# Two of the last turn's jobs rearranged: mirror copies shared with VectorE, layer-norm statistics from VectorE's statistics instruction, last store in two pieces

### What does this kernel compute?

```
# x: (8, 2048, 64) f32, adj: (8, 2048, 2048) f32, U: (2048, 16)
Ws  = 0.5 * (adj + swapaxes(adj, -1, -2))
A   = sigmoid(U @ U.T)
K   = Ws * A[None, :, :]
deg = maximum(K.sum(axis=-1), 1e-12)
d   = rsqrt(deg)
K   = K * d[:, :, None] * d[:, None, :]
y   = w_scale * einsum('bnm,bmc->bnc', K, x)
out = layernorm(x + y, axis=-1, eps=1e-5)     # mean and variance over the 64 channels
```

### What does the change do?

Three things change, all in the last turn. Of the seven mirrors the second, fourth and sixth (512 columns each) are copied and summed by VectorE, with a semaphore of their own. In the layer norm of each half, the sum, the mean, the squares and their sum give way to eight statistics instructions, one for each node tile of 64 channels, each of which gives count, mean and sum of squared deviations of the even and of the odd channels; six short instructions on 8 columns put the two sets together. The centring subtraction stays, but nothing that leads to the deviation waits for it. The last scaling of the second half is done in two pieces of 256 columns, and each is stored by a DMA of its own.

```diff
--- before.py
+++ after.py
@@ -99,10 +99,17 @@
         return b * sum(e[2] in kinds for e in ENTRIES) - sum(not e[1] for e in ENTRIES if e[2] in kinds) + of_turn
 
     def mirrors_copied(b, j):
-        return entries_done(b, j, ("mirror",))
+
+        return entries_done(b, j, ("mirror",)) - (last_on_dve(j) if is_last(b) else 0)
 
     def is_zero(b):
         return isinstance(b, int) and b == 0
+
+
+    ON_DVE = [j for j, e in enumerate(ENTRIES) if not e[1] and e[2] == "mirror"][1::2]
+
+    def last_on_dve(j):
+        return sum(i <= j for i in ON_DVE)
 
 
 
@@ -163,6 +170,8 @@
         sq_sum = sb("sq_sum", [P, T])
         std = sb("std", [P, T])
         rstd = sb("rstd", [P, T])
+        stats = sb("stats", [P, T, 6])
+        mean_diff = sb("mean_diff", [P, T])
         eps_ln = sb("eps_ln", [P, 1])
 
         Y = ctx.enter_context(nc.psum_tensor("Y", [P, NS // 2, CH], f32))
@@ -218,6 +227,7 @@
         row_summed = sem("row_summed")
         entry_turned = sem("entry_turned")
         mirror_copied = sem("mirror_copied")
+        last_copied = sem("last_copied")
         y_copied = sem("y_copied")
         deg_summed = sem("deg_summed")
         deg_made = sem("deg_made")
@@ -233,8 +243,9 @@
         std_done = sem("std_done")
         last_step = sem("last_step")
         last_std = sem("last_std")
+        last_stats = sem("last_stats")
         out_stored = sem("out_stored")
-        H_STEPS, HP_STEPS, CONSTS, LAST_STEPS, HT = 3, 6, 4, 9, T // 2
+        H_STEPS, HP_STEPS, CONSTS, LAST_STEPS, HT = 3, 6, 4, 11, T // 2
 
         adj_v = adj.rearrange("b (s t p) m -> b s p t m", t=W, p=P)
         x_v = x.rearrange("b (t p) c -> b p t c", p=P)
@@ -316,10 +327,10 @@
             store(B - 2)
             sp.wait_ge(out_stored, (B - 1) * 16)
             load_h(B - 1)
-            for k in range(2):
-                sp.wait_ge(last_step, LAST_STEPS * (k + 1))
-                sp.dma_start(out_v[B - 1, :, HT * k:HT * (k + 1), :], H[:, HT * k:HT * (k + 1), :]).then_inc(out_stored, 16)
-            sp.wait_ge(out_stored, 16 * (B + 1))
+            for steps, t0, t1 in ((LAST_STEPS, 0, HT), (2 * LAST_STEPS, HT, HT + W), (2 * LAST_STEPS + 1, HT + W, T)):
+                sp.wait_ge(last_step, steps)
+                sp.dma_start(out_v[B - 1, :, t0:t1, :], H[:, t0:t1, :]).then_inc(out_stored, 16)
+            sp.wait_ge(out_stored, 16 * (B + 2))
 
         @block.gpsimd
         def _(pool):
@@ -473,7 +484,8 @@
                     for j, (step, own, kind, _) in enumerate(ENTRIES):
                         if step == s and (not first if not own else not last):
                             if kind == "mirror":
-                                copy_mirror(b, j)
+                                if not (last and j in ON_DVE):
+                                    copy_mirror(b, j)
                             elif not last:
                                 copy_turned(b, j)
                     if not last:
@@ -541,9 +553,22 @@
             LAST_ENTRY = [max((int(not own), j) for j, (_, own, kind, what) in enumerate(ENTRIES)
                               if kind == "mirror" and what[1] == R) for R in range(NS)]
 
+            def copy_last_mirror(j):
+                I, S, t = ENTRIES[j][3]
+                w = W if I < S else t
+                part = I if I < S else NS
+                dve.wait_ge(entry_turned, entries_done(B, j))
+
+                dve.tensor_tensor_reduce(out=K[:, S, I, t, 0:P * w], in0=MB[:, j % NMB, 0:P * w],
+                                         in1=per_channel[:, 0:1].broadcast_to([P, P * w]), scale=float(C), scalar=0.0,
+                                         op0=ALU.mult, op1=ALU.add,
+                                         accum_out=deg_parts[:, W * S + t, part:part + 1]).then_inc(last_copied, 1)
+
             def sum_degrees(q, R):
                 later, j = LAST_ENTRY[R]
                 dve.wait_ge(mirror_copied, mirrors_copied(q + later, j))
+                if later and is_last(q + later):
+                    dve.wait_ge(last_copied, last_on_dve(j))
                 rows = [n for n in POOL_JOINS if ROWS[n][1] <= R]
                 dve.wait_ge(row_summed, q * NPJ + len(rows))
                 dve.wait_ge(dve_joined, q * NDJ + len([n for n in DVE_JOINS if ROWS[n][1] <= R]))
@@ -581,19 +606,29 @@
                 dve.wait_ge(last_step, steps + 1)
                 dve.tensor_tensor(part_h, part_h, part_t, ALU.add).then_inc(last_step, 1)
                 dve.wait_ge(last_step, steps + 2)
-                dve.tensor_reduce(total[:, t0:t1], part_h, AX.X, ALU.add).then_inc(last_step, 1)
+
+                for t in range(t0, t1):
+                    dve.bn_stats(stats[:, t, :], H[:, t, :]).then_inc(last_stats, 1)
+                dve.wait_ge(last_stats, t1)
+                own = slice(t0, t1)
+                dve.tensor_tensor(mean_diff[:, own], stats[:, own, 1], stats[:, own, 4], ALU.subtract).then_inc(last_step, 1)
+                dve.tensor_tensor(sq_sum[:, own], stats[:, own, 2], stats[:, own, 5], ALU.add).then_inc(last_step, 1)
+                dve.tensor_tensor(total[:, own], stats[:, own, 1], stats[:, own, 4], ALU.add).then_inc(last_step, 1)
                 dve.wait_ge(last_step, steps + 3)
-                dve.tensor_scalar(mean[:, t0:t1], total[:, t0:t1], 1.0 / C, None, ALU.mult).then_inc(last_step, 1)
-                dve.wait_ge(last_step, steps + 4)
+                dve.tensor_tensor(mean_diff[:, own], mean_diff[:, own], mean_diff[:, own], ALU.mult).then_inc(last_step, 1)
+                dve.wait_ge(last_step, steps + 6)
+
+                dve.scalar_tensor_tensor(out=sq_sum[:, own], in0=mean_diff[:, own], scalar=C / 4, in1=sq_sum[:, own],
+                                         op0=ALU.mult, op1=ALU.add).then_inc(last_step, 1)
+                dve.tensor_scalar(mean[:, own], total[:, own], 0.5, None, ALU.mult).then_inc(last_step, 1)
+                dve.wait_ge(last_step, steps + 8)
                 dve.tensor_tensor(part_h, part_h, by_node(mean, t0, t1), ALU.subtract).then_inc(last_step, 1)
-                dve.wait_ge(last_step, steps + 5)
-                dve.tensor_tensor(part_t, part_h, part_h, ALU.mult).then_inc(last_step, 1)
-                dve.wait_ge(last_step, steps + 6)
-                dve.tensor_reduce(sq_sum[:, t0:t1], part_t, AX.X, ALU.add).then_inc(last_step, 1)
                 dve.wait_ge(last_std, k + 1)
-                dve.reciprocal(rstd[:, t0:t1], std[:, t0:t1]).then_inc(last_step, 1)
-                dve.wait_ge(last_step, steps + 8)
-                dve.tensor_tensor(part_h, part_h, by_node(rstd, t0, t1), ALU.mult).then_inc(last_step, 1)
+                dve.reciprocal(rstd[:, own], std[:, own]).then_inc(last_step, 1)
+                dve.wait_ge(last_step, steps + 10)
+
+                for p0, p1 in ((t0, t1),) if k == 0 else ((t0, t0 + W), (t0 + W, t1)):
+                    dve.tensor_tensor(H[:, p0:p1, :], H[:, p0:p1, :], by_node(rstd, p0, p1), ALU.mult).then_inc(last_step, 1)
 
             def batch(b, first, last):
                 for f in range(NF):
@@ -604,6 +639,10 @@
                         for n in rows:
                             if n in DVE_JOINS:
                                 join(b, n, first)
+                    if last:
+                        for j in ON_DVE:
+                            if ENTRIES[j][0] == f:
+                                copy_last_mirror(j)
                     for R in range(NS):
                         if not last and SUM_AT[R] == f:
                             sum_degrees(b, R)
@@ -707,7 +746,9 @@
                         pe.wait_ge(left_copied, NS)
                         return
                     b, before = b - 1, max(i for i in range(NE) if (i - j) % NMB == 0)
-                if ENTRIES[before][2] == "mirror":
+                if is_last(b) and before in ON_DVE:
+                    pe.wait_ge(last_copied, last_on_dve(before))
+                elif ENTRIES[before][2] == "mirror":
                     pe.wait_ge(mirror_copied, mirrors_copied(b, before))
                 else:
                     pe.wait_ge(y_copied, (b - 1) * (NS // 2) + ENTRIES[before][3][0] + 1)
```

### Where does the old version spend its time?

How to read it: one execution, slowest core, us unless ns; L and a number is a source line. 1 busy time by engine, 2 the same in 40 slices (tenths; PEclk the granted TensorE clock), 3 DMA queues, 4 the chain that set the end, 5 groups by cost and what they waited for, 6 DMA issues and landing times.

```text
span 509.5 us, 11468 instructions
## 1 busy us (share of the span) xinstructions
PE 494.6 (97%) x3274; PEld 312.1 (61%) x3274; DVE 349.5 (69%) x922; ACT 272.8 (54%) x889; POOL 214.8 (42%) x189
## 2 busy tenths in 40 slices
PE   8989999999999999999999999999999999999992
PEld 7557574766657555575747556665747666575530
DVE  5758675677847775677847776677756778477526
ACT  6888453664626544564727555464536646265510
POOL 2334214184533824275332934357241845338200
PEclk9999999999999999999999999999999999999997
DMA  7899959999699979999699997999699996997031
GB/s 239 279 357 350 375 182 285 332 348 366 186 342 335 372 255 273 340 346 368 190 322 340 373 329 211 334 337 377 198 306 356 357 365 172 340 338 249 15 69 41
DMA packets 145088, 147.14 MB, mean 289 GB/s; under 512 B 54960, under 2 KB 104112, under 8 KB 145072
## 3 DMA queue, kind: packets, MB, share of 16 engines
q1 hardware_dynamic: 145072, 146.95, 89.4%
HBM read 142.74 MB, written 4.19 MB: 288 GB/s over the span
## 4 chain that ended last, share of the span: by engine, by line
PE 96%; ACT 2%; DVE 1%; issue 0%; POOL 0%; POOLq 0%
PE Y L747 45%; PE FB L699 25%; PE MB L724 20%; PE Y L664 1%; PE MB L734 1%; PE Y L666 1%; PE Y L640 1%; ACT A L415 1%; ACT K L428 1%; PE MB L650 0%; PE FB L650 0%; ACT L445 0%; PE FB L734 0%; ACT K L420 0%; PE Y L650 0%
## 5 line engine op out<-in xcount | busy, mean ns | idle before, releaser
L747 PE MATMUL Y<-K,Z 128*64 128x512 f32 x1024 | 231.9, 598 | 0.0
L428 ACT ACTIVATE K<-MB 128x512 f32<-128x512 f32 (+3 forms) x288 | 149.6, 525 | 93.2 <-PE MB L724 90.7
L341 POOL TENSOR_TENSOR K<-K,A 128x512 f32<-128x512 f32 x96 | 122.1, 1279 | 138.4 <-DVE K L528 137.8
L528 DVE TENSOR_TENSOR FB<-FB,K 128x512 f32<-128x512 f32 (+1 forms) x224 | 126.9, 580 | 60.4 <-PE FB L699 58.1
L747 PEld LDWEIGHTS Y<-K,Z 128*64 128x64 f32 x1024 | 68.5, 136 | 124.2 <-issue 124.2
L724 PE MATMUL MB<-ident,K 128*128 128x128 f32 x960 | 140.6, 273 | 1.1 <-ACT K L428 1.0
L535 DVE CUSTOM_DVE_ANT_0 K<-FB,A 128x512 f32<-128x512 f32 (+1 forms) x224 | 126.4, 575 | 7.7
L699 PE MATMUL FB<-ident,L 128*128 128x128 f32 x768 | 113.4, 275 | 0.3 <-DVE deg_parts L535 0.2
L724 PEld LDWEIGHTS MB<-ident,K 128*128 128x128 f32 x960 | 111.1, 140 | 3.0 <-issue 2.6
L699 PEld LDWEIGHTS FB<-ident,L 128*128 128x128 f32 x768 | 87.5, 140 | 27.2 <-issue 18.6
L528 DVE TENSOR_TENSOR K<-FB,K 128x512 f32<-128x512 f32 x96 | 66.0, 688 | 51.7 <-PE FB L699 51.6
(11 more groups left out here) (67 smaller groups left out, 207.9 us busy)
## 6 DMA issues: line engine op xcount, KB each, us to landing
K<-in_adj SPq DMA_DIRECT2D x80, 1024.0 KB, 9.1
L<-in_adj SPq DMA_DIRECT2D x96, 512.0 KB, 6.8
Z<-in_x SPq DMA_DIRECT2D x32, 128.0 KB, 7.0
HY<-in_x SPq DMA_DIRECT2D x8, 512.0 KB, 8.8
out<-HY SPq DMA_DIRECT2D x7, 512.0 KB, 4.9
out<-HY SPq DMA_DIRECT2D x2, 256.0 KB, 2.6
K<-in_L_gnn_U SPq DMA_DIRECT2D x1, 128.0 KB, 2.9
ws<-in_L_gnn_w_scale SPq DMA_DIRECT2D x1, 0.5 KB, 4.2
```

The costliest lines, as they stand in the source:

```text
L341: pool.tensor_tensor(K[:, I, S, t, :], K[:, I, S, t, :], A[:, a_at[n]:a_at[n + 1]], ALU.mult).then_inc(pool_joined, 1)
L428: act.activation(K[:, S, I, t, 0:P * w], MB[:, j % NMB, 0:P * w], ACT.Copy, accum_out=deg_parts[:, W * S + t, part:part + 1]).then_inc(mir ...
L528: dve.tensor_tensor(goal, bank, own, ALU.add).then_inc(add_done, 1)
L747: last = pe.matmul(Y[C * h:C * (h + 1), k, :], Z[:, W * R + t, :], K[:, R, 2 * k + h, t, :], start=(R == 0 and t == 0), stop=(R == NS - 1 ...
```

### How long did it take before?

| | |
|---|---|
| median of 3 runs | 513.07 us (512.1 to 513.4) |
| profiled execution, its own time | 511.34 us |
| its span | 509.5 us |
| TensorE busy | 494.6 us (97%) |
| VectorE busy | 349.5 us (69%) |
| ScalarE busy | 272.8 us (54%) |
| GpSimd busy | 214.8 us (42%) |

### Did it help?

The kernel needs nearly the same time, 0.35% less.

The changed kernel takes 510.43 us (510.18 to 512.31, 8 runs) against 512.79 us (512.1 to 513.6, 8 runs) for the kernel before, run beside it. The ratio is 0.9965, with a 95% interval of 0.9953 to 0.9977: 1.8 us less, between 1.2 and 2.4. This ratio is not the quotient of the two medians, which lie 2.4 us apart; where the two differ, the text goes by the ratio and its interval.

The account below looks back on a forecast made before the run. TensorE was taken to bound the kernel until the last products end, then VectorE's second-half chain and its store. Mirrors 0.1, statistics 0.9 and store 0.3 made 1.3 us off 513.07, so 511.8 us, range 510.8 to 512.9.

Parts of the forecast that it names:

- shorter statistics chain: Second half of the last layer norm, residual add to last scaling: 3.5 us instead of 4.36, 0.9 us less.
- The guess of 0.15 us for a 64-column instruction: Layer norm statistics on VectorE: estimated 0.15 us for each 64-column instruction, 1.2 us for eight.
- The six short ones: Layer norm, after the eight statistics instructions: 0.16 us each, partly overlapped, about 0.7 us of chain.
- only the second half's saving counts: Last layer norm: the first half's chain is hidden behind products, so its saving was not counted.
- The mirrors: Last turn's mirror copies: sharing frees ScalarE but hardly the bank TensorE waits for; about 0.1 us less.
- The store: Last store, in two pieces: 0.6 us less to move, but the piece ahead is still queued, so 0.3 us counted.
- The sum: Whole kernel: 0.1 + 0.9 + 0.3 = 1.3 us off 513.07, so 511.8 us, 0.25% less.
- The chances: Whole kernel: faster by over 0.3% 0.38, within 0.3% 0.56, slower by over 0.3% 0.06.
- The other side: Statistics instructions cost about 0.3 us each, third store another 0.5 us: 513.4 us; slower by over 0.3% had chance 0.06.

### Why the prediction held, and where its terms were off

The main cause of the gain is the shorter statistics chain in the second half of the last layer norm, which nothing covers. With the statistics changed alone the kernel took 511.05 us, ratio 0.9974 (0.9963 to 0.9984), and the chain from the residual add to the end of the scaling went from 4.36 to 3.40 us, 0.96 us less. The prediction had reckoned 0.9 us, with 0.07 us of it spent on scaling in two pieces; the whole change, which has the two pieces, took 3.47 us for the chain, 0.89 us less.

- **Which passes go.** Two reductions and a squaring over 512 columns, 0.69 us each, and ScalarE's root at 0.3 us leave the chain. Eight statistics instructions (1.14 us with the wait behind them), six short ones, and nothing for the root, take their place, because the root now runs while VectorE subtracts the mean. The guess of 0.15 us for a 64-column instruction was a little high: eight took 1.11 us. The six short ones took 0.74 us, with 0.7 reckoned.
- **What was rightly left out.** The prediction said that only the second half's saving counts, since the first half's chain is hidden behind products. The trace agrees: VectorE began the second half after 1.70 us of waiting for TensorE instead of 0.74, so the 0.96 us saved in the first half went into waiting.
- **A page that bears on it.** The Trainium skill, "VectorE: DVE Perf Modes", section "The TRN2 errata — SBUF-src ops pay a fixed extra latency per instruction", gives (N+151)/0.96 ns for an fp32 tensor_tensor add of N columns: 691 ns for 512, and by the same formula an estimate of 424 ns for 256. This case's trace agrees, with 0.69 us and 0.42 us. Its advice of tiles of 512 or more would speak against eight instructions of 64 columns. One of them lasted 0.212 us in the trace, but eight in a row with no waits between them took 1.11 us and not 1.7, as each began 0.08 us before the one ahead of it had ended. Against two reductions and a squaring of 0.69 us each the small tiles still won.
- **The mirrors.** The prediction said that a PSUM bank and not ScalarE is what TensorE waits for, and that sharing the copies would bring about 0.1 us. The mechanism was right; the 0.1 us was not there. With only the mirrors shared the kernel took 512.19 us, ratio 0.9996 (0.9985 to 1.0008), and the stretch from the first mirror to the next product 3.48 us instead of 3.47. The prediction gave no reason for its 0.1 us. The chain through the stretch goes by one bank, from the first mirror over the fourth to the seventh, and VectorE's copy of 512 columns lasted 0.69 us, as ScalarE's with its sum did. TensorE's short rest ahead of the fifth mirror went away, and the one ahead of the seventh grew from 0.24 to 0.42 us. With all copies on ScalarE and the seventh mirror in another bank the stretch was 3.25 us in the one trace taken.
- **The store.** The prediction counted 0.3 us for storing the second half in two pieces. With the split alone the kernel took 511.97 us, ratio 0.9986 (0.9974 to 0.9998), and its trace was 0.26 us shorter from the first mirror to the end. From the last scaling's end to the end of the kernel it was 2.7 us instead of 3.0, the 0.3 us counted, and the second scaling instruction gave 0.07 us of that back. The cause is the earlier start: the data began to move 0.96 us after the first piece was scaled, and that piece was done 0.27 us sooner than the whole would have been. As the prediction said, a smaller last piece does not land sooner by its size, since the piece ahead is still being moved: 256 KB took the same 1.30 us in either form.
- **The sum.** Reckoned 1.3 us off 513.07; the two traces of the whole change show 1.2 us from the first mirror on, and the prediction without its 0.1 us for the mirrors comes to the same. The timed ratios are larger, 0.9965 (0.9953 to 0.9977) and 0.9971 (0.996 to 0.9981), 1.8 and 1.5 us. The stretch of 481 us ahead of the changed code moved by up to 1.06 us between traces, which is nearly as large as the gain; the rest over 1.2 us is within that, and 1.2 us is at the edge of the first interval and inside the second. But in every comparison the timed gain was 0.2 to 0.6 us above the trace's, and that was not traced to a cause.
- **The chances.** The likeliest case was given as within 0.3%, at 0.56, and the first measurement came out at 0.35% less, the second at 0.29%. The forecast of 0.25% stood so near the bound that this step decided nothing; the likeliest case missed by a hair in one measurement and was met in the other. Of 513.07 us the ratio 0.9965 makes 511.3 us, inside the range of 510.8 to 512.9; the forecast was 511.8 us. The median of the changed kernel itself, 510.43 us, lies below that range, beside a kernel before at 512.79 us. So the mechanism and the 1.2 us of the traces bear the prediction out better than the total does.
- **The other side.** The prediction's way to a slower kernel had each statistics instruction cost twice its columns, 0.3 us, and the third store another half a microsecond. The trace gives 0.14 us for each of eight, and an end that comes 0.3 us sooner after the last scaling. That way was also added up wrongly. Eight times 0.15 us more is 1.2 us, over the 0.9 gained, so the chain would not have gained nothing but lost 0.3 us; with the half microsecond on top and the 0.1 us of the mirrors taken off, the time would be 513.8 us and not 513.4. Either lies outside the stated range, which ends at 512.9.

### What carries over to other kernels?

At the end of a kernel, price the chain of the part that nothing covers, pass by pass: here a shorter chain of statistics there gave 0.96 us, and relief for an engine that ran 54% busy gave nothing. Where a buffer goes round a ring, follow one buffer from user to user before sharing its copies out: if the copy that ends the last wait takes as long on the other engine, sharing does not shorten the wait; here one more buffer took 0.22 us off. Splitting a last store paid here by the 0.27 us by which the first piece could start earlier, not by the smaller last piece.

### What did the runs show of the hardware that was not expected?

- Eight statistics instructions of 64 columns, each lasting 0.212 us, took 1.11 us together, so their starts lay 0.13 us apart. Six instructions on 8 columns of 0.16 to 0.17 us each started 0.08 to 0.09 us apart where none waited for the one before, and 0.19 us apart where one did (503.82 to 504.01). So short dependent instructions cost about twice what independent ones cost here.
- The last store of 256 KB moves data for less than half of the 3.0 us behind the last scaling: 0.95 us pass before the first data and 0.75 us after the last. Of these 0.75 us only the first part is the store's. Issued at 506.53, it lands 2.6 us later, at 509.1, and the span ends at 509.5; so the end of the span is not the landing, as the description of the profile before has it, but 0.4 us behind it. The Trainium skill, "DMA: Bandwidth & Descriptors", section "Anatomy of one DMA — SWDGE (gpsimd) path", puts the fixed part of a DMA on that path, issued by GpSimd, at about 2.0 us, most of it completion. The store here is issued by SyncE and differs: from issue to landing 2.6 - 1.3 = 1.3 us are fixed, 0.92 us of them ahead of the data (506.53 to 507.45).
